# A six-phase graph network on one core: the order of high and low matrix products in the last four layers

## The chip, the core and the metric

The kernel runs on one core of a Trainium2 chip. The metric is the device time of one execution in microseconds (us), the median of several runs. The profile, and every row of the trace, comes from one execution of its own.

## What is computed

The input is a matrix x of 3327 rows and 256 features and a sparse, weighted adjacency matrix adj of 3327 × 3327, stored dense in float32. Each of four blocks normalizes x, takes the relu and adds a graph layer to x:

```
h = max(layernorm(x), 0);  x = x + L0(h)   # adj @ (h W) / degree, concatenated, times lin_W
h = max(layernorm(x), 0);  x = x + L1(h)   # adj' = tanh(adj * adj), top 700 a row; relu(adj' @ h2 + b)
h = max(layernorm(x), 0);  x = x + L2(h)   # relu(adj @ (sum over 32 experts) + node @ b)
h = max(layernorm(x), 0);  x = x + L3(h)   # three times: n = layernorm(relu(A @ h_i) + n), h_i+1 = n W + b
```

So adj is multiplied six times. The program calls these phases LAYER0, LAYER1, LAYER2, LAYER3A, LAYER3B and LAYER3C. The last four are the ones that the change touches.

## The kernel before, in words

Rows are padded to 26 tiles of 128. Each phase walks over the 26 row tiles of adj. For a tile it needs the sum over 26 blocks of 128 × 128 of adj, times the 256 features of those 128 rows. The blocks are held in two halves q = 0 and 1 of 13 blocks (`HB`). TensorE multiplies in a float32 form of less precision, so each number is cut in a high and a low part: HI is a copy of the raw half in that form, LO is raw minus HI. One tile has two sorts of products:

- the **high product** of a block: HI times [high part | low part] of the features, 512 columns wide, into the tile's PSUM bank (line 1453),
- the **low product** of a block: LO times the high part, 256 columns wide, into the first half of the same bank (line 1464).

`part(p, k, q, low)` (line 1426) issues the 13 products of one sort for one half. In the four last layers a tile's order on TensorE is: 13 high and 13 low for q = 0, 13 high for q = 1, then the `turn` of the tile before (two transposes, line 1499), in LAYER2 also a small product with the node's bias (line 1721), then 13 low for q = 1, and then `dense_a` of the tile before (six products of 256 columns, line 1520). LAYER3C has no turn and no dense product. The first tile of LAYER3A, 3B and 3C takes the turn and the dense product of the layer before in between, at places given by three tables (lines 1495 to 1497), and issues its last block apart, since the features of that block are made last.

What stands around TensorE, each on one queue that works in order, for a step k:

- SyncE loads the raw half of two tiles ahead (line 408) when the LO of the item four before it is made; in LAYER3C it also loads the old x.
- ScalarE (step, line 864): `cross` of tile k−1 copies the second half of its bank to CROSS once its last low product is done (line 598); `next_high` of tile k−2 (line 698); `hi` for tile k+1, q = 0 (line 587), which waits until the high products of tile k's same half are done; `row` and `turned` of k−1 (the high part HTHI of the turned tile); in LAYER2 `spill` (line 691), which issues a DMA of X of tile k−1 to DRAM, since its place is taken by the features of the next layer; `hi` for tile k+1, q = 1; in LAYER3C the output's DMA.
- VectorE (step, line 1361): `sums` of k−1 (main part plus CROSS, norm's statistics, line 971); `next_low` of k−2 (line 1098), which in LAYER2 waits for the landing of that tile's spill; `lo` for tile k, q = 1 (line 963); `scaled` of k−1, which makes ROW for the turn; `lo` for tile k+1, q = 0; `turned` of k−1 (HTLO); `dense` of k−1, which takes the dense product out of its bank.
- GpSimd makes one power, RSTD, for each tile.

Semaphores tie them. The two that the change moves are set in `part`, on the last product of each sort of a half:

```
mm.then_inc(hi_used, 1)    # after 13 high products: ScalarE may write this half of HI again
mm.then_inc(lo_used, 1)    # after 13 low products: VectorE may write this half of LO again
pe.wait_ge(lo_ready, RAW_PRIME + n + 1)    # ahead of the first low product
```

Of the kernel before, what the change touches and what calls it, by code (L numbers as in the profile page):

```python
# [23 lines left out]
P = 128  # L24
# [3 lines left out]
F = 256  # L28
# [3 lines left out]
TOP = 700  # L32
NBITS = 31
ONE = 4
HC = 2 * F + ONE
EPS = 1e-5
LAYER0, LAYER1, LAYER2, LAYER3A, LAYER3B, LAYER3C = range(6)
# [45 lines left out]
def beyond(value):  # L83

    return not isinstance(value, int) or value > 0
# [6 lines left out]
def build(nc, x, adjn, adjb, adjf, neigh_w, lin_wt, w_proj, b_proj, w_gcn, b_gcn, e_w1, e_w2, e_b, w1, b1, w2, b2, w3, b3,  # L92
          g1, be1, g2, be2, g3, be3, out):
    with ExitStack() as ctx:
# [211 lines left out]
        def lo_of(j):  # L306
            return H[:, j, F + ONE:HC]

# [53 lines left out]
        def both_parts(p, j):  # L362

            if p in IN_OTHER:
                return bass.AP(LOW_HIGH, j * F, [[away + T * F, P], [away, 2], [1, F]])
            return bass.AP(H, j * HC, [[T * HC, P], [F + ONE, 2], [1, F]])

# [1049 lines left out]
        def _(pe):  # L1417
# [8 lines left out]
            def part(p, k, q, low, between={}, blocks=(0, HB)):  # L1426


                n = 2 * T * p + 2 * k.t + q
                s = k.s  # L1430
                end = q == 1

                def cut_is_there(j):

                    if p and isinstance(k.t, int) and k.t == 0:
                        pe.wait_ge(*low_parts(p, q * HB + j))
                if not low:
                    pe.wait_ge(hi_ready, n + 1)
                    for j in range(*blocks):
                        if j in between:  # L1440
                            between[j]()
                        lhs = HI[:, q, j * P:(j + 1) * P]
                        b = q * HB + j
                        cut_is_there(j)
                        begin = q == 0 and j == 0
                        if p <= LAYER1:

                            w = F + 2 if p == LAYER0 else F
                            nc.tensor.matmul(pacc[s][:, 0:w], lhs, H[:, b, 0:w], start=begin, stop=False)  # L1449
                            mm = nc.tensor.matmul(pacc[s][:, 0:F], lhs, lo_of(b), start=False,  # L1450
                                                  stop=end and j == HB - 1)
                        else:
                            mm = nc.tensor.matmul(pacc[s][:, :], lhs, both_parts(p, b), start=begin,  # L1453
                                                  stop=end and j == HB - 1)
                    if blocks[1] == HB:
                        mm.then_inc(hi_used, 1)
                else:
                    w = F + 2 if p == LAYER0 else F
                    pe.wait_ge(lo_ready, RAW_PRIME + n + 1)
                    for j in range(*blocks):  # L1460
                        if j in between:
                            between[j]()
                        b = q * HB + j
                        mm = nc.tensor.matmul(pacc[s][:, 0:w], LO[:, q, j * P:(j + 1) * P],  # L1464
                                              H[:, b, 0:w] if p == LAYER0 else high_part(p, b),
                                              start=False, stop=False, skip_group_check=True)
                    if blocks[1] == HB:
                        mm.then_inc(lo_used, 1)

            def bias_row(p, k):  # L1470

# [20 lines left out]
                pe.wait_ge(over_ready, 1)  # L1492
                nc.tensor.matmul(pflag[0:2, 0:T], ONEB[:, :], OVER[:, :], start=True, stop=True).then_inc(over_summed, 1)

            TURN_AT = {LAYER1: 6, LAYER3A: 1, LAYER3B: 7, LAYER3C: 7}
            DENSE_AT = {LAYER1: 11, LAYER3A: 6}
            DENSE_LOW_AT = {LAYER3B: 3, LAYER3C: 3}

            def turn(p, k):
                n = T * p + k.t  # L1500
# [112 lines left out]
            for p in ALL:  # L1613
# [57 lines left out]
                def step(k):  # L1671
# [18 lines left out]
                    into_layer1 = p == LAYER0 and k is LAST  # L1690
                    if p == LAYER0 and beyond(k.t):
                        count(p, k)
                    part(p, k, 0, False, {5: over_sum} if into_layer1 else {})
                    part(p, k, 0, True)
                    if p == LAYER0 and not beyond(k.t):
# [5 lines left out]
                        turn(p, k.prev())  # L1701
                    if k.s == 1 and beyond(k.u):
                        dense_b(p, Tile(k.u - 1, 0))
                    if p in OVERLAP and not beyond(k.t):

                        most = (0, HB - 1)
                        turn_last, dense_last = lambda: turn(p - 1, LAST), lambda: dense_a(p - 1, LAST)
                        part(p, k, 1, False, {TURN_AT[p]: turn_last, DENSE_AT.get(p): dense_last}, most)
                        part(p, k, 1, True, {DENSE_LOW_AT.get(p): dense_last}, most)
                        part(p, k, 1, False, blocks=(HB - 1, HB))  # L1710
                        part(p, k, 1, True, blocks=(HB - 1, HB))
                        return
                    part(p, k, 1, False)
                    if beyond(k.t) and not into_layer1 and p != LAYER1:
                        turn(p, k.prev())
                    if p == LAYER2:

                        pe.wait_ge(ntt_ready, k.t + 1)
                        if not beyond(k.t):
                            pe.wait_ge(nbr_ready, 1)  # L1720
                        nc.tensor.matmul(pacc[k.s][:, 0:F], NTT[0:3 * K, :], NBR[0:3 * K, :], start=False, stop=False,
                                         skip_group_check=True)
                    part(p, k, 1, True)
                    if into_layer1:
                        general()
# [46 lines left out]
```

## Time and profile before

| | us |
|---|---|
| median of 3 runs | 2265.84 (2265.5 to 2266.84) |
| the profiled execution's own time | 2271.43 |
| its span, first to last instruction | 2269.6 |
| TensorE busy | 2232.8 (98%), 13749 products |
| VectorE busy | 1706.8 (75%) |
| ScalarE busy | 880.3 (39%) |
| GpSimd busy | 299.0 (13%) |
| mean granted clock of TensorE | 0.995 of full speed |

Products on TensorE overlap: a new one starts before the last has left the array, so the time of one product is longer than the step from one to the next. Steps are read here as the time between the starts of two groups, divided by the number of products. PE stands for TensorE, PEld for its weight loads, DVE for VectorE, ACT for ScalarE, POOL for GpSimd and SP for SyncE. A name with q (ACTq, SPq) is the engine's sequencer, which issues a DMA.

### The profile page before, as it was taken

The numbers are of one execution on the slowest core, as the hardware profiler recorded it, in microseconds if no ns is written. First come the engines' busy times: TensorE is split into PE (matmuls) and PEld (weight loads), VectorE is DVE, ScalarE is ACT, GpSimd is POOL, SyncE is SP. The second block draws the span as 40 slices with busy tenths as digits, with TensorE's granted clock in tenths as the row PEclk, the third lists the DMA queues.
The fourth block names the chain that finished last, engine by engine and source line by source line (L and its number), as shares of the span: only waits on it lengthen the run. The fifth ranks groups of instructions, "written<-read, shape, count | busy, mean of one in ns | idle before, by whom it ended". The sixth has DMA issues, their size and how long they took to land.

```text
span 2269.6 us, 42752 instructions
## 1 busy us (share of the span) xinstructions
PE 2232.8 (98%) x13749; PEld 1974.2 (87%) x13749; DVE 1706.8 (75%) x3450; ACT 880.3 (39%) x1148; POOL 299.0 (13%) x360
## 2 busy tenths in 40 slices
PE   8999999999999999999999999999999999999998
PEld 6899998999988888888888888888888888888887
DVE  6787878988876666666668666677777777778877
ACT  5444446777720000000003444444444444443332
POOL 5000002655500000000000000000000000002221
PEclk9999999999999999999999999999999999999999
DMA  3444443555410000000102554555555454556664
GB/s 139 145 150 150 150 150 111 177 166 179 136 49 19 10 19 10 19 19 10 70 0 78 182 174 162 192 168 179 165 166 181 162 173 161 177 170 218 219 210 135
DMA packets 63148, 292.25 MB, mean 129 GB/s; under 512 B 7296, under 2 KB 20704, under 8 KB 62944
## 3 DMA queue, kind: packets, MB, share of 16 engines
q1 hardware_dynamic: 52928, 282.09, 37.9%
q10 hardware_dynamic: 10144, 9.31, 1.3%
q8 instruction: 27, 0.44, 0.1%
q14 instruction: 49, 0.40, 0.1%
HBM read 284.56 MB, written 6.82 MB: 128 GB/s over the span
## 4 chain that ended last, share of the span: by engine, by line
PE 89%; DVE 3%; DMA 2%; issue 2%; ACT 1%; DVEq 0%; ACTq 0%; POOL 0%; POOLq 0%
PE bank L1422 29%; PE bank L1453 25%; PE bank L1464 19%; PE bank L1449 7%; PE bank L1450 7%; DMA adj_top<-X 2%; DVE LO L968 1%; PE bank L1511 1%; PE bank L1485 0%; ACT H L689 0%; PE bank L1540 0%; DVE RAW L960 0%; PE bank L1542 0%; DVE HTLO L1058 0%; PE bank L1475 0%
## 5 line engine op out<-in xcount | busy, mean ns | idle before, releaser
L1422 PE MATMUL bank<-EHI,H 128*128 128x512 f32 x1664 | 523.1, 395 | 2.7 <-DVE ACC L1281 2.2
L1281 DVE SCALAR_TENSOR_TENSOR ACC<-bank,NODE,ACC 128x256 f32<-128x256 f32 x806 | 352.2, 479 | 179.1 <-PE bank L1422 164.3
L1422 PEld LDWEIGHTS bank<-EHI,H 128*128 128x128 f32 x1664 | 313.4, 188 | 77.7 <-issue 2.6
L562 POOL TENSOR_TENSOR RSTD<-VE,HALF 128x1 f32 (+1 forms) x130 | 126.8, 976 | 1807.2 <-DVE VE L1014 1807.2
L1464 PE MATMUL bank<-H,LO 128*128 128x256 f32 (+1 forms) x2704 | 361.3, 284 | 0.0
L1464 PEld LDWEIGHTS bank<-H,LO 128*128 128x128 f32 x2704 | 340.3, 189 | 4.9
L596 ACT ACTIVATE HI<-RAW 128x1664 fp32r<-128x1664 f32 x156 | 248.7, 1595 | 230.9 <-PE bank L1453 134.4
L1453 PE MATMUL bank<-LOW_HIGH,HI 128*128 128x512 f32 x1352 | 333.3, 395 | 1.0 <-DVE LOW_HIGH L1103 1.0
L1453 PE MATMUL bank<-H,HI 128*128 128x512 f32 x1352 | 332.5, 395 | 0.7 <-DVE H L1103 0.7
L1449 PE MATMUL bank<-H,HI 128*128 128x258 f32 (+1 forms) x1326 | 327.7, 287 | 1.8 <-DVE H L1150 1.3
L1422 PE MATMUL bank<-ELO,H 128*128 128x512 f32 x832 | 328.2, 395 | 0.0
L1450 PE MATMUL bank<-H,HI 128*128 128x256 f32 x1326 | 321.0, 282 | 0.0
L968 DVE TENSOR_TENSOR LO<-RAW,HI 128x1664 fp32r<-128x1664 f32 x156 | 294.4, 1887 | 9.3 <-ACT HI L596 7.4
L1453 PEld LDWEIGHTS bank<-LOW_HIGH,HI 128*128 128x128 f32 x1352 | 246.8, 188 | 53.0 <-issue 1.4
L1453 PEld LDWEIGHTS bank<-H,HI 128*128 128x128 f32 x1352 | 246.4, 188 | 50.6 <-issue 0.8
L1449 PEld LDWEIGHTS bank<-H,HI 128*128 128x128 f32 x1326 | 252.1, 190 | 2.4 <-DVE H L1150 1.7
L1450 PEld LDWEIGHTS bank<-H,HI 128*128 128x128 f32 x1326 | 250.9, 189 | 0.0
L810 ACT ACTIVATE EHI<-EW 128x1024 fp32r<-128x1024 f32 x16 | 16.9, 1059 | 482.7 <-PE bank L1422 481.5
L1422 PEld LDWEIGHTS bank<-ELO,H 128*128 128x128 f32 x832 | 156.8, 188 | 35.9
L1464 PE MATMUL bank<-LOW_HIGH,LO 128*128 128x256 f32 x1352 | 180.7, 284 | 0.0
L1464 PEld LDWEIGHTS bank<-LOW_HIGH,LO 128*128 128x128 f32 x1352 | 174.0, 190 | 7.2
L596 ACT ACTIVATE HI<-RAWY 128x1664 fp32r<-128x1664 f32 x52 | 83.1, 1598 | 102.6 <-PE bank L1453 102.5
(180 smaller groups left out, 2556.5 us busy)
## 6 DMA issues: line engine op xcount, KB each, us to landing
RAW<-in_adjb SPq DMA_DIRECT2D x156, 832.0 KB, 4.5
RAWX<-in_adjb SPq DMA_DIRECT2D x52, 832.0 KB, 4.5
RAWY<-in_adjb SPq DMA_DIRECT2D x52, 832.0 KB, 4.6
RAWZ<-in_adjb SPq DMA_DIRECT2D x52, 832.0 KB, 4.5
EW<-in_e_w SPq DMA_DIRECT2D x16, 512.0 KB, 3.4
adj_top<-X ACTq DMA_DIRECT2D x26, 128.0 KB, 5.7
XL<-adj_top SPq DMA_DIRECT2D x26, 128.0 KB, 4.2
out<-XL ACTq DMA_DIRECT2D x26, 128.0 KB, 2.4
```

The lines of the kernel that those rows point to most:

```text
L562: nc.gpsimd.tensor_tensor(column(RSTD, k.t), column(VE, k.t), HALF[:, 0:1], ALU.pow).then_inc(rstd_done, 1)
L596: nc.scalar.activation(HI[:, q, :], raw_of(p, k, q), ACT.Copy).then_inc(hi_ready, 1)
L810: nc.scalar.activation(EHI[s][:, :, :], EW[:, s, :, :], ACT.Copy).then_inc(ehi_ready, 1)
L968: nc.vector.tensor_tensor(LO[:, q, :], raw_of(p, k, q), HI[:, q, :].bitcast(F32), ALU.subtract).then_inc(lo_ready, 1)
L1281: nc.vector.scalar_tensor_tensor(out=ACC[:, t, :], in0=source, scalar=column(NODE[:, t, :], 2 * i + k), in1=ACC[:, t, :], op0=ALU.mult, op ...
L1422: mm = nc.tensor.matmul(psum, lhs(l, a), rhs(r, a), start=a == 0 and i == 0, stop=a == C - 1 and i == 2)
L1449: nc.tensor.matmul(pacc[s][:, 0:w], lhs, H[:, b, 0:w], start=begin, stop=False)
L1450: mm = nc.tensor.matmul(pacc[s][:, 0:F], lhs, lo_of(b), start=False, stop=end and j == HB - 1)
L1453: mm = nc.tensor.matmul(pacc[s][:, :], lhs, both_parts(p, b), start=begin, stop=end and j == HB - 1)
L1464: mm = nc.tensor.matmul(pacc[s][:, 0:w], LO[:, q, j * P:(j + 1) * P], H[:, b, 0:w] if p == LAYER0 else high_part(p, b), start=False, stop= ...
L1511: mm = nc.tensor.transpose(pt[:, a * P:(a + 1) * P], ROW[:, a * P:(a + 1) * P], IDN[:, :])
```

## The change

In the four layers of `AFTER` (LAYER2, 3A, 3B, 3C) TensorE's order within a half is written anew by `both_products`: high products 0 to 3, then high product i and low product i − 4 in turn for i = 4 to 12, then low products 9 to 12. The wait for `lo_ready` stands behind high product 4. `hi_used` is still set by high product 12, `lo_used` by low product 12. Turn and node product (`rows`) move from behind high product 12 of q = 1 to ahead of its high product 9; in the first tiles the turn stands ahead of high product 1 (3A) or 6 (3B, 3C), the dense product ahead of high product 6 or 11. `part` loses the branch that served these layers.

```diff
--- before.py
+++ after.py
@@ -32,6 +32,7 @@
 TOP = 700
 NBITS = 31
 ONE = 4
+LAG = 4
 HC = 2 * F + ONE
 EPS = 1e-5
 LAYER0, LAYER1, LAYER2, LAYER3A, LAYER3B, LAYER3C = range(6)
@@ -1443,15 +1444,9 @@
                         b = q * HB + j
                         cut_is_there(j)
                         begin = q == 0 and j == 0
-                        if p <= LAYER1:
-
-                            w = F + 2 if p == LAYER0 else F
-                            nc.tensor.matmul(pacc[s][:, 0:w], lhs, H[:, b, 0:w], start=begin, stop=False)
-                            mm = nc.tensor.matmul(pacc[s][:, 0:F], lhs, lo_of(b), start=False,
-                                                  stop=end and j == HB - 1)
-                        else:
-                            mm = nc.tensor.matmul(pacc[s][:, :], lhs, both_parts(p, b), start=begin,
-                                                  stop=end and j == HB - 1)
+                        w = F + 2 if p == LAYER0 else F
+                        nc.tensor.matmul(pacc[s][:, 0:w], lhs, H[:, b, 0:w], start=begin, stop=False)
+                        mm = nc.tensor.matmul(pacc[s][:, 0:F], lhs, lo_of(b), start=False, stop=end and j == HB - 1)
                     if blocks[1] == HB:
                         mm.then_inc(hi_used, 1)
                 else:
@@ -1467,6 +1462,36 @@
                     if blocks[1] == HB:
                         mm.then_inc(lo_used, 1)
 
+            def both_products(p, k, q, between={}, blocks=(0, HB)):
+
+                n = 2 * T * p + 2 * k.t + q
+                lag = min(LAG, blocks[1] - blocks[0])
+
+                def high(j):
+                    if isinstance(k.t, int) and k.t == 0:
+                        pe.wait_ge(*low_parts(p, q * HB + j))
+                    mm = nc.tensor.matmul(pacc[k.s][:, :], HI[:, q, j * P:(j + 1) * P], both_parts(p, q * HB + j),
+                                          start=q == 0 and j == 0, stop=q == 1 and j == HB - 1)
+                    if j == HB - 1:
+                        mm.then_inc(hi_used, 1)
+
+                def low(j):
+                    mm = nc.tensor.matmul(pacc[k.s][:, 0:F], LO[:, q, j * P:(j + 1) * P], high_part(p, q * HB + j),
+                                          start=False, stop=False, skip_group_check=True)
+                    if j == HB - 1:
+                        mm.then_inc(lo_used, 1)
+
+                pe.wait_ge(hi_ready, n + 1)
+                for i in range(blocks[0], blocks[1] + lag):
+                    if i in between:
+                        between[i]()
+                    if i < blocks[1]:
+                        high(i)
+                    if i == blocks[0] + lag:
+                        pe.wait_ge(lo_ready, RAW_PRIME + n + 1)
+                    if i >= blocks[0] + lag:
+                        low(i - lag)
+
             def bias_row(p, k):
 
                 if p == LAYER1:
@@ -1492,9 +1517,9 @@
                 pe.wait_ge(over_ready, 1)
                 nc.tensor.matmul(pflag[0:2, 0:T], ONEB[:, :], OVER[:, :], start=True, stop=True).then_inc(over_summed, 1)
 
-            TURN_AT = {LAYER1: 6, LAYER3A: 1, LAYER3B: 7, LAYER3C: 7}
-            DENSE_AT = {LAYER1: 11, LAYER3A: 6}
-            DENSE_LOW_AT = {LAYER3B: 3, LAYER3C: 3}
+            TURN_AT = {LAYER1: 6, LAYER3A: 1, LAYER3B: 6, LAYER3C: 6}
+            DENSE_AT = {LAYER1: 11, LAYER3A: 6, LAYER3B: 11, LAYER3C: 11}
+            ROWS_AT = 9
 
             def turn(p, k):
                 n = T * p + k.t
@@ -1690,6 +1715,28 @@
                     into_layer1 = p == LAYER0 and k is LAST
                     if p == LAYER0 and beyond(k.t):
                         count(p, k)
+                    if p in AFTER:
+                        both_products(p, k, 0)
+                        if p in L3 and not beyond(k.t):
+                            both_products(p, k, 1, {TURN_AT[p]: lambda: turn(p - 1, LAST),
+                                                    DENSE_AT[p]: lambda: dense_a(p - 1, LAST)}, (0, HB - 1))
+                            both_products(p, k, 1, {}, (HB - 1, HB))
+                            return
+
+                        def rows():
+                            if beyond(k.t):
+                                turn(p, k.prev())
+                            if p == LAYER2:
+
+                                pe.wait_ge(ntt_ready, k.t + 1)
+                                if not beyond(k.t):
+                                    pe.wait_ge(nbr_ready, 1)
+                                nc.tensor.matmul(pacc[k.s][:, 0:F], NTT[0:3 * K, :], NBR[0:3 * K, :], start=False,
+                                                 stop=False, skip_group_check=True)
+                        both_products(p, k, 1, {ROWS_AT: rows})
+                        if beyond(k.t):
+                            dense_a(p, k.prev())
+                        return
                     part(p, k, 0, False, {5: over_sum} if into_layer1 else {})
                     part(p, k, 0, True)
                     if p == LAYER0 and not beyond(k.t):
@@ -1701,25 +1748,9 @@
                         turn(p, k.prev())
                     if k.s == 1 and beyond(k.u):
                         dense_b(p, Tile(k.u - 1, 0))
-                    if p in OVERLAP and not beyond(k.t):
-
-                        most = (0, HB - 1)
-                        turn_last, dense_last = lambda: turn(p - 1, LAST), lambda: dense_a(p - 1, LAST)
-                        part(p, k, 1, False, {TURN_AT[p]: turn_last, DENSE_AT.get(p): dense_last}, most)
-                        part(p, k, 1, True, {DENSE_LOW_AT.get(p): dense_last}, most)
-                        part(p, k, 1, False, blocks=(HB - 1, HB))
-                        part(p, k, 1, True, blocks=(HB - 1, HB))
-                        return
                     part(p, k, 1, False)
                     if beyond(k.t) and not into_layer1 and p != LAYER1:
                         turn(p, k.prev())
-                    if p == LAYER2:
-
-                        pe.wait_ge(ntt_ready, k.t + 1)
-                        if not beyond(k.t):
-                            pe.wait_ge(nbr_ready, 1)
-                        nc.tensor.matmul(pacc[k.s][:, 0:F], NTT[0:3 * K, :], NBR[0:3 * K, :], start=False, stop=False,
-                                         skip_group_check=True)
                     part(p, k, 1, True)
                     if into_layer1:
                         general()
```

## Rows read from the trace of the kernel before

**Rows 1.** First line of the page.

```profile
span 2269.6 us, 42752 instructions
```

**Rows 2.** Table by stretch: us, busy time by engine (instructions), clock, DMA; LAYER2; the sum.

```profile
1221.80:1493.30 271.50, 267.85 (x1604) 235.56 (x1605) 185.10 (x405) 129.76 (x180) 15.36 (x25) 1.00 0.53 175
...
sum 1040.30, PE 1033.24 PEld 904.60 DVE 788.18 ACT 463.75 POOL 107.42; mean PE 258.31 PEld 226.15 DVE 197.04 ACT 115.94 POOL 26.85
```

**Rows 3.** Timeline, LAYER3A, a tile and the next: start, us, engine, line, operation.

```profile
1555.27 3.20 PE L1453 MATMUL bank<-LOW_HIGH,HI 128*128 128x512 f32 x13
...
1556.05 0.43 DVE L995 TENSOR_TENSOR SUM<-bank,CROSS 128x256 f32<-128x256 f32 x1
...
1558.30 1.71 PE L1464 MATMUL bank<-LOW_HIGH,LO 128*128 128x256 f32 x13
...
1559.22 1.88 DVE L968 TENSOR_TENSOR LO<-RAW,HI 128x1664 fp32r<-128x1664 f32 x1
...
1559.85 3.19 PE L1453 MATMUL bank<-LOW_HIGH,HI 128*128 128x512 f32 x13
...
1563.58 1.59 ACT L596 ACTIVATE HI<-RAWZ 128x1664 fp32r<-128x1664 f32 x1
...
1564.66 0.39 PE L1422 MATMUL bank<-WHI,HTHI 128*128 128x256 f32 x2
...
1565.06 0.37 ACT L605 ACTIVATE CROSS<-bank 128x256 f32<-128x256 f32 x1
...
1565.34 3.20 PE L1453 MATMUL bank<-LOW_HIGH,HI 128*128 128x512 f32 x13
...
1569.02 1.88 DVE L968 TENSOR_TENSOR LO<-RAWZ,HI 128x1664 fp32r<-128x1664 f32 x1
```

**Rows 4.** Timeline, LAYER2, a late spill and what waits for it.

```profile
1384.33 0.33 SPq L412 DMA_DIRECT2D RAWZ<-in_adjb  x1
...
1386.14 10.52 SPq L412 DMA_DIRECT2D RAW<-in_adjb  x2
...
1386.34 0.34 ACTq L696 DMA_DIRECT2D adj_top<-X  x1
...
1393.88 0.48 DVE L1103 SCALAR_TENSOR_TENSOR LOW_HIGH<-R,DINV,LOW_HIGH  x1 [2.48 <-DMA adj_top<-X]
1394.28 1.88 DVE L968 TENSOR_TENSOR LO<-RAW,HI 128x1664 fp32r<-128x1664 f32 x1
```

**Rows 5.** The spill's tile, LAYER2 from its third tile on.

```profile
DMA to landing us min/median/max: 4.3/5.8/7.2
```

**Rows 6.** Timeline, LAYER2, an early spill.

```profile
1460.01 0.38 PE L1511 MATMUL bank<-IDN,ROW 128*128 128x128 f32 x2
...
1460.63 0.35 ACTq L696 DMA_DIRECT2D adj_top<-X  x1
1460.83 0.33 SPq L412 DMA_DIRECT2D RAWY<-in_adjb  x1
...
1465.88 0.49 DVE L1103 SCALAR_TENSOR_TENSOR LOW_HIGH<-R,DINV,LOW_HIGH  x1 [0.17 <-issue]
```

**Rows 7.** Groups of instructions on the page: count, busy us, mean ns, idle before.

```profile
L1464 PEld LDWEIGHTS bank<-LOW_HIGH,LO 128*128 128x128 f32 x1352 | 174.0, 190 | 7.2
```

**Rows 8.** Timeline, LAYER3C, end of a tile and the next.

```profile
2114.00 1.71 PE L1464 MATMUL bank<-LOW_HIGH,LO 128*128 128x256 f32 x13
2114.27 1.60 ACT L596 ACTIVATE HI<-RAW 128x1664 fp32r<-128x1664 f32 x1 [2.98 <-PE bank L1453]
...
2115.54 3.19 PE L1453 MATMUL bank<-LOW_HIGH,HI 128*128 128x512 f32 x13
2115.82 0.38 ACT L605 ACTIVATE CROSS<-bank 128x256 f32<-128x256 f32 x1
...
2116.24 0.42 DVE L995 TENSOR_TENSOR SUM<-bank,CROSS 128x256 f32<-128x256 f32 x1 [0.37 <-ACT CROSS L605]
...
2118.86 1.89 DVE L968 TENSOR_TENSOR LO<-RAW,HI 128x1664 fp32r<-128x1664 f32 x1
```

## The prediction

> **What bounds the kernel now.** I read the page first: the span is 2269.6 us [rows 1]. The profiled execution took 2271.43 us and the median of the runs is 2265.84 us, 5.6 us less; I work out a difference from the trace and put it on the median. The table by stretch comes next: cut at the first product of each of the four layers and at the last one's end, it gives 1040.30 us, of which TensorE is idle for 1040.30 − 1033.24 = 7.1 us [rows 2]. So the whole stretch is TensorE's, and an edit of its order that adds no faster product can return about 7 us at most.
>
> The timeline of one tile of LAYER3A shows what the change touches. I count from a tile's first high product (1555.27). Thirteen high products take 3.03 us, .233 each; thirteen low ones 1.55 us, .119 each; the second half starts at 4.58, the dense product at 9.39 (1564.66), the next tile at 10.07 [rows 3]. VectorE makes LO for the second half inside that tile: it ends at 1559.22 + 1.88, which is 5.83 after the start, and in the tile after at 1569.02 + 1.88, 5.56 after its start. Today it is needed only after the second half's thirteen high products, 4.58 + 3.03 = 7.61. **This cover of some 1.8 us is what the change spends.**
>
> LAYER2 has a longer chain. LO waits there on VectorE behind `next_low`, and that waits for the spill of X, the DMA that ScalarE issues after the turn of the tile before. In the late kind of tile the spill is issued at 1386.34, .20 behind SP's second load of adjacency (1386.14), and VectorE stands 2.48 us for it [rows 4]. Over the layer it lands after 4.3 to 7.2 us, median 5.8 [rows 5]. In the early kind the spill is issued .20 ahead of the second load (1460.63, 1460.83), and `next_low` at 1465.88 does not wait for it, so it took under 5.3 us [rows 6]. Today the lateness meets a wait that stands behind all thirteen high products.
>
> **The change, part by part.**
>
> *The same products in another order.* Nothing is added or removed. The 3.03 and the 1.55 us hold one passage from high to low and one back, so I count .352 per block either way: 0. As bounds: the dense product's six steps, also 256 columns wide, take .68 us, .113 each [rows 3]. If the 9 of 13 low products that now stand between high ones (9 × 208 halves = 1,872) came down to that, it is −11 us; as much the other way is +11.
> The Trainium skill ("TensorE: Matmul & The Clock Gate", Back-to-back issue gap) gives 262 cycles for 256 columns, 109 ns, where the load of weights does not count. By it the 1,872 would return about 19 us; the .119 of this trace, the passages included, is what I go by.
>
> *The wait for LO moves forward.* `low(0)` of a half now stands behind five high products: 4.58 + 5 × .233 = 5.75 in the second half. Behind its wait TensorE's queue holds the other eight high products, the turn, in LAYER2 the node product, and the dense product; ScalarE's HTHI, the spill and the next HI, and VectorE's HTLO wait for those. A wait that binds also shows the weight load of the product: one lasts .190 [rows 7], so between 0 and .19; I take .16 from LO's end to the first product.
>
> *HI is released later.* `hi_used` sits on the last high product. Thirteen low products stood behind it, now five, .60 us. In LAYER3C ScalarE starts HI .27 after the first product behind the last high one (2114.00, 2114.27), 1.27 before the tile ends at 2115.54 [rows 8]. Then: .60 − .27 = .33 before it, .94 later. CROSS stands behind HI on ScalarE and starts .11 before HI's end (1565.06 against 1563.58 + 1.59 [rows 3]), so 1.60 − .33 − .11 = 1.16 into the next tile, where it starts at .28 today; SUM follows .42 later, at 1.58 in place of .70. VectorE is in order, so LO shifts by the same .88: its end (2118.86 + 1.89, which is 5.21) becomes 6.09. Stall: 6.09 + .16 − 5.75 = .50 in each of 22 tiles (the first two and last two have other work on VectorE): **+11 us**, bounds 0 and 22 × .53 = 12.
> In LAYER3A and 3B the dense product follows: HI starts at 9.39 − .60 + .27 = 9.06 (8.31 today), ends at 10.65, CROSS starts .47 into the next tile and SUM at .89; it is at .78 today (1556.05). LO ends at 5.94; in the other tiles, 5.56 today, between 5.67 and 5.94. Stalls of .35, and of .08 to .35; mean .29 in 44 tiles: **+13 us**, bounds 0 and 16.
>
> *LAYER2's turn moves, and the spill with it.* From LO's end: .16, then L0 and four pairs (.119 + 4 × .352 = 1.53), the turn, and .62 later the spill (1460.01, 1460.63): 2.31. SP issues its first load .17 after LO's end (the two issues in the row of 1386.14 end at 1396.66, the second is .33 long; LO ends at 1394.28 + 1.88 = 1396.16) and the second 1.81 later (1384.33, 1386.14): 1.98. So the spill comes .33 behind the second load in every tile: every tile is of the late kind. The loop then closes: turn to spill .62, landing D, .34 to `next_low` (1386.34 + 7.2 against 1393.88), 2.28 to LO's end, 1.69 to the next turn: 4.93 + D. Issued .2 behind the load D was 7.2; the late ones lie between 5.8 and 7.2; I take 6.8, nearer to the row whose place is nearest. That is 11.73 us a tile, against 271.5 / 26 = 10.44 today [rows 2], over 23 tiles: **+30 us**. Bounds: D of 5.8 gives +7, of 7.2 +39. The 3.7 us that TensorE is idle in this layer today [rows 2] are within the 10.44; the new wait stands ahead of the turn, so what it delays next is the spill itself.
>
> *First tiles and the turn elsewhere.* In LAYER3A's first tile two low products (2 × .119) slip ahead of the dense one; in 3B and 3C turn and dense change places with a few products. Each layer's tile 1 meets the new wait as well. Together +1 us, an estimate between 0 and 3. SP's loads keep their distance to LO's end, and GpSimd's queue is moved past nothing.
>
> **Sum:** 30 + 13 + 11 + 1 = +55 us; the profiled execution would become 2326 us, the median 2321.
>
> **Rivals.**
> *The spill keeps ahead.* If it lands in under 5.3 us whatever stands before it, LAYER2's loop is 4.93 + 5.3 = 10.2, TensorE bounds the layer and the 3.7 us that it is idle there [rows 2] return: −4 + 13 + 11 + 1 = +21, 2287 us. For it: .33 us is a thin margin, and the early kind exists. Against: a late TensorE makes the spill later, not earlier.
> *The cover is enough (faster).* Place: the wait at `low(0)` of the second half. It decides at LO's end 5.59 after the tile's start: LAYER3C (5.21) and every other tile of 3A (5.56) meet that today, so if ScalarE's later HI did not push SUM, and LAYER2's chain shortened, the kernel would stay TensorE's. Price: up to 7.1 us of idle time back, and up to 11 from shorter low products; middle −10, 2256 us. Against: CROSS starts right at HI's end in LAYER3A [rows 3], and with any D over 5.3 LAYER2's loop is longer than its tile. (The rule of the Trainium skill named above, "TensorE: Matmul & The Clock Gate", would make the 11 a 19.)
> *No difference:* gains and stalls cancel, 2266 us. It needs both halves of the sum to be wrong.
> *Worse:* the stalls of over 1 us in LAYER2 let TensorE's granted clock, 1.00 in this stretch [rows 2], fall, or D goes to its maximum: 2345 us and more.
>
> **How the numbers follow.** Chances: forecast .64 (2300 to 2342 by the bounds above), the spill ahead .15, worse .08, cover enough .08, no difference .05. The range 2284 to 2342 takes in the forecast's own bounds and the first rival, and leaves out about 2 in 10. A measurement of this kernel tells some 0.2% (4.5 us) from no change: slower .64 + .15 + .08 = .87, within .05, faster .08.
>
> **What would show it.** Right: in LAYER2 idle time of TensorE ahead of a low product, ended by LO, of about 1.4 us in each tile, SP's second load just ahead of each spill, VectorE waiting for the spill in every tile; in LAYER3C CROSS starting over 1 us into the tile and a TensorE idle time of .3 to .5 ended by LO; the waits for HTLO gone. Wrong: no such waits and tiles of 10.07 and 9.16 us as today; spills of under 5.3 us; or low steps between high ones well off .119.

## The result, and the profile after

The changed kernel takes 2309.35 us (median of 4 runs, 2307.88 to 2309.93) against 2265.79 (4 runs of the kernel before beside it, 2265.5 to 2266.84): a ratio of 1.0191, 95% interval 1.0178 to 1.0205, or +43.6 us. It is slower, as forecast, and lies within the range; the forecast of +55 us was 11 us too high.

The page's first line, beside [rows 1], and its chain that ended last, by line:

```profile
span 2308.0 us, 42752 instructions
...
PE bank L1423 27%; PE bank L1473 14%; PE bank L1479 9%; PE bank L1448 7%; PE bank L1449 7%; PE bank L1459 6%; DVE LO L969 6%; DMA adj_top<-X 5%; PE bank L1536 1%; DVE ST L1008 1%; DVE SUM L996 1%; DVE Y L1005 1%; DVE SUM L1002 1%; ACT CROSS L606 1%; ACTq L669 0%
```

The same 42752 instructions, and a longer chain through two things that are not TensorE: LO on VectorE (L969, 6%; L968 before, 1%) and the spill, `adj_top<-X` (5%; 2% before). The table by stretch says where. Layers are cut at the first high product of each (LAYER2, 3A, 3B, 3C); the columns are those of [rows 2]. After:

```profile
1215.40:1507.70 292.30, 271.38 (x1604) 233.42 (x1605) 186.05 (x405) 125.50 (x179) 15.35 (x25) 1.00 0.49 163
1507.70:1778.00 270.30, 268.70 (x1563) 228.58 (x1562) 206.62 (x414) 124.37 (x158) 19.00 (x26) 1.00 0.51 166
1778.00:2048.80 270.80, 267.58 (x1562) 229.09 (x1561) 208.03 (x417) 124.42 (x158) 18.73 (x26) 1.00 0.51 166
2048.80:2300.70 251.90, 245.63 (x1362) 205.31 (x1360) 190.41 (x367) 89.22 (x81) 54.31 (x26) 1.00 0.59 190
sum 1085.30, PE 1053.29 PEld 896.40 DVE 791.11 ACT 463.51 POOL 107.39; mean PE 263.32 PEld 224.10 DVE 197.78 ACT 115.88 POOL 26.85
```

The same view of the kernel before has 271.50 for LAYER2 and 1040.30 in all [rows 2], and 263.40, 265.40 and 240.00 for the three others. So LAYER2 grows by 20.8 us (271.5 to 292.3), LAYER3A 6.9, 3B 5.4, 3C 11.9: 45.0 in all. The granted clock is 1.00 in each row, so none of it is the clock's. The spans differ by less, 2308.0 − 2269.6 = 38.4: LAYER2 begins 6.4 us earlier in the profiled execution after (1215.4 against 1221.8), in code that the change leaves alone. The last section says why. For that reason **single layers are compared here by their stretch, not by the span.**

What PE waits for in these four layers (us in total, times, longest), after:

```profile
PE bank L1479 <- DVE LO L969: 25.9, 44, 1.6
```

and before:

```profile
PE bank L1422 <- DVE HTLO L1058: 3.8, 8, 0.9
```

The wait for HTLO is gone and one of low products for LO has come, 44 times: 22 in LAYER2 (20.8 us) and 22 in LAYER3C. The list counts from the modelled end of the product before, so it shows 25.9 of the 45 us, and none of the short pauses of 3A and 3B. Starts of products show them all. Three tiles of the timeline after, from LAYER2, 3A and 3C (high products L1473, low L1479, CROSS L606, SUM L996, turn L1536):

```profile
1415.68 9.88 SPq L413 DMA_DIRECT2D RAW<-in_adjb  x2
...
1416.01 0.34 ACTq L697 DMA_DIRECT2D adj_top<-X  x1
...
1422.78 0.48 DVE L1104 SCALAR_TENSOR_TENSOR LOW_HIGH<-R,DINV,LOW_HIGH  x1 [1.24 <-DMA adj_top<-X]
...
1423.18 1.88 DVE L969 TENSOR_TENSOR LO<-RAW,HI 128x1664 fp32r<-128x1664 f32 x1
...
1425.12 0.38 PE L1479 MATMUL bank<-H,LO 128*128 128x256 f32 x1 [0.86 <-DVE LO L969]
...
1426.74 0.38 PE L1536 MATMUL bank<-IDN,ROW 128*128 128x128 f32 x2
...
1427.03 0.33 SPq L413 DMA_DIRECT2D RAWY<-in_adjb  x1
...
1427.36 0.35 ACTq L697 DMA_DIRECT2D adj_top<-X  x1
...
1592.00 1.33 PE L1473 MATMUL bank<-LOW_HIGH,HI 128*128 128x512 f32 x5
...
1592.49 0.36 ACT L606 ACTIVATE CROSS<-bank 128x256 f32<-128x256 f32 x1
...
1596.05 1.88 DVE L969 TENSOR_TENSOR LO<-RAW,HI 128x1664 fp32r<-128x1664 f32 x1
...
2147.25 1.32 PE L1473 MATMUL bank<-LOW_HIGH,HI 128*128 128x512 f32 x5
...
2148.44 0.36 ACT L606 ACTIVATE CROSS<-bank 128x256 f32<-128x256 f32 x1
...
2148.83 0.42 DVE L996 TENSOR_TENSOR SUM<-bank,CROSS 128x256 f32<-128x256 f32 x1 [0.83 <-ACT CROSS L606]
...
2151.45 1.89 DVE L969 TENSOR_TENSOR LO<-RAW,HI 128x1664 fp32r<-128x1664 f32 x1
...
2151.83 1.31 PE L1473 MATMUL bank<-LOW_HIGH,HI 128*128 128x512 f32 x5
...
2153.40 0.39 PE L1479 MATMUL bank<-LOW_HIGH,LO 128*128 128x256 f32 x1 [0.26 <-DVE LO L969]
...
2153.62 0.39 PE L1473 MATMUL bank<-LOW_HIGH,HI 128*128 128x512 f32 x1
...
2153.85 0.28 PE L1479 MATMUL bank<-LOW_HIGH,LO 128*128 128x256 f32 x1
...
2153.97 0.39 PE L1473 MATMUL bank<-LOW_HIGH,HI 128*128 128x512 f32 x1
...
2156.88 1.33 PE L1473 MATMUL bank<-LOW_HIGH,HI 128*128 128x512 f32 x5
```

Read **LAYER3C** from 2147.25. CROSS starts 1.19 into the tile, SUM 1.58, LO ends at 2151.45 + 1.89, which is 6.09. The first low product comes .06 later (2153.40) and the high one after it another .22 (2153.62), where the next such step takes .12 (2153.85 to 2153.97); .06 + .10 is the .16 of restart. The tile lasts 9.63 (to 2156.88); it took 9.16 before. **LAYER3A**, from 1592.00: CROSS at .49, LO's end at 5.93; tiles of 10.3 to 10.4 in place of 10.07.

**LAYER2** is a closed loop. The spill of 1416.01 stands .33 behind SP's second load (1415.68); `next_low` follows its landing at 1422.78; LO ends at 1425.06, the low product starts at 1425.12, the turn at 1426.74, and the next spill at 1427.36, again .33 behind SP's load of 1427.03. From spill to spill: 11.35 us. Of the 24 spills from 1235 us on, 21 are issued .32 to .34 behind the second load, two .07 and .19 behind it, and the last one .07 ahead of the next. The view of the spill's tile over them:

```profile
  DVE LOW_HIGH L1104: 29.1, 23
...
DMA to landing us min/median/max: 5.8/6.4/7.1
```

The landing was 4.3 to 7.2, median 5.8, before [rows 5]; now the short ones are gone, and VectorE waits 23 times, 29.1 us. Before it waited 16 times, 23.5 us, but the wait for LO stood behind all thirteen high products then, and TensorE's own wait, for HTLO, came to 3.8 us in all.

### The profile page after: what moved, and what is told of

It is laid out like the page before. It is cut to its first block, busy times and chain, and to the rows that moved or that the text cites. A ratio compares the mean times of both kernels' runs of the same rounds, so it can differ in the third digit from the quotient of the medians.

```text
span 2308.0 us, 42752 instructions
## 1 busy us (share of the span) xinstructions
PE 2248.2 (97%) x13749; PEld 1961.6 (85%) x13749; DVE 1709.2 (74%) x3450; ACT 880.0 (38%) x1148; POOL 299.2 (13%) x360
## 4 chain that ended last, share of the span: by engine, by line
PE 72%; DVE 11%; DMA 5%; issue 4%; ACT 2%; ACTq 1%; DVEq 1%; POOL 0%; POOLq 0%
PE bank L1423 27%; PE bank L1473 14%; PE bank L1479 9%; PE bank L1448 7%; PE bank L1449 7%; PE bank L1459 6%; DVE LO L969 6%; DMA adj_top<-X 5%; PE bank L1536 1%; DVE ST L1008 1%; DVE SUM L996 1%; DVE Y L1005 1%; DVE SUM L1002 1%; ACT CROSS L606 1%; ACTq L669 0%
## 5 line engine op out<-in xcount | busy, mean ns | idle before, releaser
L1473 PE MATMUL bank<-LOW_HIGH,HI 128*128 128x512 f32 x1352 | 436.4, 397 | 1.5 <-DVE LOW_HIGH L1104 1.5
L1473 PE MATMUL bank<-H,HI 128*128 128x512 f32 x1352 | 436.6, 397 | 0.9 <-DVE H L1104 0.9
L1479 PE MATMUL bank<-H,LO 128*128 128x256 f32 x1352 | 315.8, 284 | 22.6 <-DVE LO L969 20.8
L1479 PE MATMUL bank<-LOW_HIGH,LO 128*128 128x256 f32 x1352 | 315.3, 283 | 6.1 <-DVE LO L969 5.1
L969 DVE TENSOR_TENSOR LO<-RAW,HI 128x1664 fp32r<-128x1664 f32 x156 | 294.2, 1886 | 8.1 <-ACT HI L597 6.2
L1473 PEld LDWEIGHTS bank<-LOW_HIGH,HI 128*128 128x128 f32 x1352 | 246.8, 188 | 51.2 <-issue 1.9
L1473 PEld LDWEIGHTS bank<-H,HI 128*128 128x128 f32 x1352 | 246.9, 188 | 46.3 <-issue 1.1
L1479 PEld LDWEIGHTS bank<-H,LO 128*128 128x128 f32 x1352 | 232.7, 188 | 50.8 <-DVE LO L969 43.9
L1479 PEld LDWEIGHTS bank<-LOW_HIGH,LO 128*128 128x128 f32 x1352 | 231.8, 188 | 34.5 <-DVE LO L969 27.0
L1459 PE MATMUL bank<-H,LO 128*128 128x258 f32 (+1 forms) x1352 | 180.3, 283 | 0.0
```

Source lines behind the costliest of these rows:

```text
L969: nc.vector.tensor_tensor(LO[:, q, :], raw_of(p, k, q), HI[:, q, :].bitcast(F32), ALU.subtract).then_inc(lo_ready, 1)
L1473: mm = nc.tensor.matmul(pacc[k.s][:, :], HI[:, q, j * P:(j + 1) * P], both_parts(p, q * HB + j), start=q == 0 and j == 0, stop=q == 1 and ...
L1479: mm = nc.tensor.matmul(pacc[k.s][:, 0:F], LO[:, q, j * P:(j + 1) * P], high_part(p, q * HB + j), start=False, stop=False, skip_group_chec ...
```

## The experiments

Two questions: does LAYER2's time hang on the place of the spill among SP's loads, and is the rest of the layers' loss the late release of HI that reaches LO through CROSS, or the order itself? The layers of every kernel, from the table by stretch (us):

| kernel | LAYER2 | 3A | 3B | 3C | sum |
|---|---|---|---|---|---|
| before | 271.5 | 263.4 | 265.4 | 240.0 | 1040.3 |
| after | 292.3 | 270.3 | 270.8 | 251.9 | 1085.3 |
| e1_lag13 | 265.7 | 272.2 | 274.9 | 239.6 | 1052.4 |
| e2_lag6 | 266.7 | 266.1 | 268.3 | 240.6 | 1041.6 |
| e10_lag5 | 284.5 | 265.3 | 266.8 | 243.8 | 1060.4 |
| e3_cross_first | 285.5 | 265.4 | 266.2 | 242.0 | 1059.1 |
| e6_release_only | 269.6 | 265.0 | 266.4 | 240.6 | 1041.6 |
| e4_load_behind | 269.2 | 270.0 | 271.1 | 252.1 | 1062.5 |
| e7_cross_spill | 269.1 | 265.5 | 266.1 | 241.6 | 1042.3 |
| e9_lag6_turn11 | 267.1 | 263.9 | 265.2 | 240.6 | 1036.8 |
| e8_before_spill | 265.5 | 263.3 | 265.0 | 240.2 | 1034.0 |

Ratios below are to the kernel before on the same chip, with the 95% interval.

**e1_lag13: all low products behind the high ones again, but the turn stays ahead of high product 9.**

```diff
-LAG = 4
+LAG = 13
```

> The changed kernel with a lag of 13 in place of 4: the low products stand behind all 13 high ones again, only the turn keeps its new place ahead of high product 9. Theory (the wait for LO at low product 0 is the cost): LO's deadline goes back to 7.6 us after the tile's start, so no wait for LO is left in any of the four layers, LAYER3C is back at 9.16 us a tile and LAYER2 at about 10.3. But the turn now stands at 4.58 + 9 x .233 = 6.68, and ROW is made at about 7.07 in LAYER3A and 3B: a new wait of .3 to .5 in 44 tiles, some 18 us. Together 2281 us (2274 to 2288). Rival (alternation itself, or the turn's new place, is harmless or the whole cost): 2263 if the turn's place costs nothing, 2309 if nothing of the cost is the deadline's.

Measured: 2282.21 us, 1.0083 (1.0066 to 1.0099). The waits for LO are gone, LAYER3C is back, and LAYER2 is 5.8 us faster than before: the turn stands four high products earlier, and so the spill is issued earlier, in most tiles .2 to .8 ahead of the second load. It does not land sooner after its issue (3.9 to 7.0 us, median 6.0). But 3A and 3B are slow for another reason, here in the list of PE's waits:

```profile
PE bank L1536 <- DVE ROW L1043: 12.4, 25, 1.2
```

With all low products at the end of a half, TensorE comes to the early turn before VectorE has made ROW: 272.2 + 274.9 − 263.4 − 265.4 = 18.3 us. So the move of the turn alone has a price in 3A and 3B, which the order of the changed kernel hides (its own list has .7 us for this wait).

**e2_lag6: the low products follow six blocks behind.**

```diff
-LAG = 4
+LAG = 6
```

> The changed kernel with a lag of 6 in place of 4. LO's deadline in the second half moves from 5.75 to 4.58 + 7 x .233 = 6.21, seven low products in place of five stand behind the last high one, so HI and CROSS come .24 earlier, and in LAYER2 the spill comes about 1.5 us behind LO's end, ahead of the second load at 1.98. Theory: no wait for LO in LAYER3A, 3B and 3C (LO ends at 5.5 to 5.9), spills of about 5 us and tiles of about 10.3 in LAYER2; a small wait of the turn for ROW (.1 to .2 in every other tile of 3A and 3B, 4 us). 2268 us (2262 to 2275). Rival (the alternation of high and low products itself costs, about the same for any lag below 13): 2295 to 2309. Rival (the spill is as slow ahead of the second load as behind it): LAYER2 keeps most of its 21 us, 2285.

Measured: 2270.68 us, 1.0022 (1.0011 to 1.0033), 2.7 over the number expected. LAYER3C is at 240.6 and LAYER2 at 266.7, where the spills land after 3.4 to 6.2, median 5.4. Two blocks more of cover take back 43.7 of the 45.0 us, in an order that still alternates. 3A and 3B stay 2.7 and 2.9 above the kernel before, with a wait for ROW ahead of the turn (3.2 us, 8 times); LAYER2 is 4.8 below it.

**e10_lag5: five blocks behind.**

```diff
-LAG = 4
+LAG = 5
```

> The changed kernel with a lag of 5. LO's deadline is 4.58 + 6 x .233 = 5.98, HI and CROSS come .12 sooner than at lag 4, the turn comes .12 + 3 x .352 behind low product 0. Theory (thresholds, not shares): in LAYER3C LO ends at 5.97 and a wait of .05 to .1 stays; in 3A and 3B LO ends at 5.9 or sooner, no wait for LO, the turn at 7.16 just meets ROW; in LAYER2 the spill comes 1.9 us behind LO's end and the second load 1.98, so it stands a little ahead and lands in about 5 us: nearly all is back, 2271 us (2266 to 2282; if the spill falls behind in some tiles, up to 10 more). Rival (the cost goes down by equal shares with the lag, from 2309 at 4 to 2271 at 6): 2290.

Measured: 2287.39 us, 1.0105 (1.0087 to 1.0122): above the 2266 to 2282 expected, inside the 10 us more allowed for spills that fall behind, and nearer to the rival's 2290 (equal shares) than to 2271. By layers it is not equal shares: 3C gets back 8.1 of its 11.9 us and LAYER2 (284.5) 7.8 of 20.8, little more than it got at a lag of four in e3 below. Its timeline:

```profile
1365.28 10.79 SPq L413 DMA_DIRECT2D RAW<-in_adjb  x2
1365.28 0.37 ACTq L697 DMA_DIRECT2D adj_top<-X  x1
...
1373.29 0.48 DVE L1104 SCALAR_TENSOR_TENSOR LOW_HIGH<-R,DINV,LOW_HIGH  x1 [2.47 <-DMA adj_top<-X]
```

The spill was issued level with the second load (in most tiles .01 to .02 ahead of it) and landed as late as one behind it: 3.9 to 7.6, median 6.3. What failed is the expected lead of some .1 us over the load: being level is not being ahead. Most of LAYER2's loss goes between a lag of five and one of six.

**e4_load_behind: SP's second load of a tile in LAYER2 waits until the spill is issued.**

```diff
                     sp.wait_ge(lo_ready, n + 1)
+                    if p == LAYER2 and q == 0:
+                        sp.wait_ge(spilled, n + 1)
...
                     act.dma_start(adjf[k.t, :, 0:F], X[:, k.t, :]).then_inc(x_out, 16)
+                    act.sem_inc(spilled, 2)
```

> The changed kernel, and in LAYER2 SyncE holds each tile's second load of adjacency back until ScalarE has issued the spill, some .3 to .4 us. Everything else stays, the spill's own place too. Theory (the spill is slow because it stands behind the second load): spills land after 4.3 to 5.3 us, LAYER2's loop falls to 4.93 + 5 = 9.9, under the tile's own 10.25, and the layer goes from 292 to about 268 us: 2285 us (2281 to 2292). Rival (the spill takes 6.5 us in this phase whatever stands ahead of it, or LAYER2's wait is the early deadline alone): 2309, spills of about 6.5 us.

Measured: 2292.81 us, 1.0122 (1.0104 to 1.0139), .8 over the upper end. LAYER2 itself fell as expected, 292.3 to 269.2, and the other layers kept the changed kernel's times. In the profiled execution (2293.13 us) what makes the whole miss its range lies ahead of LAYER2, which starts at 1221.45 here and at 1215.40 in the changed kernel's. The spill, .6 ahead of the second load:

```profile
1281.47 0.34 ACTq L701 DMA_DIRECT2D adj_top<-X  x1
...
1282.08 8.02 SPq L416 DMA_DIRECT2D RAW<-in_adjb  x2
...
1287.31 0.48 DVE L1109 SCALAR_TENSOR_TENSOR LOW_HIGH<-R,DINV,LOW_HIGH  x1 [0.30 <-issue]
```

and its landing in the view of its tile:

```profile
DMA to landing us min/median/max: 2.3/2.6/6.0
```

`next_low` no longer waits for it. The orders of TensorE, ScalarE and VectorE are those of the changed kernel, so **LAYER2's loss comes through the landing of the spill: at 2.6 us in place of 6.4 the same order takes 23.1 us less.** TensorE alone needs 265.5 us there (e8 below); 3.7 us above that stay, 1.3 of them in the layer's first tile. The new order is still part of the cause, as it puts the wait for LO ahead of the turn: the kernel before has spills as late as 7.2 us and takes only 6.0 us more than e8. And the test moved the load by .9 us, from .33 ahead of the spill to .6 behind it; what a smaller step would do it does not show.

**e3_cross_first: in 3A, 3B and 3C ScalarE copies CROSS of tile k−1 ahead of HI for q = 1 of tile k.**

```diff
-                        hi(p, k.next(), 1)
                         return
                     if old:
                         cross(p, k.prev())
+                    if p in L3:
+                        hi(p, k, 1)
...
                     if new:
-                        hi(p, k.next(), 1)
+                        if p not in L3:
+                            hi(p, k.next(), 1)
```

> The changed kernel, and in LAYER3A to 3C ScalarE takes CROSS of the tile before ahead of the second half's HI, where it stood behind it. The order on TensorE and VectorE is unchanged. Theory (HI's later release pushes CROSS, SUM and so LO): LAYER3C goes from 9.64 us a tile back to 9.16, 11 us less; in 3A and 3B LO ends at 5.84 and 5.56 again, a wait of .15 to .2 stays in every other tile, 8 us less. 2290 us (2285 to 2296), LAYER2 unchanged at 292 us. Rival (the early deadline alone makes the wait, CROSS has nothing to do with it): 2309, LAYER3C unchanged at 252 us.

Measured: 2287.77 us, 1.0100 (1.0081 to 1.0118). LAYER3C's timeline:

```profile
2150.48 1.32 PE L1475 MATMUL bank<-LOW_HIGH,HI 128*128 128x512 f32 x5
2150.76 0.39 ACT L606 ACTIVATE CROSS<-bank 128x256 f32<-128x256 f32 x1 [3.58 <-PE bank L1481]
2151.04 1.59 ACT L597 ACTIVATE HI<-RAW 128x1664 fp32r<-128x1664 f32 x1
...
2153.80 1.89 DVE L971 TENSOR_TENSOR LO<-RAW,HI 128x1664 fp32r<-128x1664 f32 x1
```

CROSS is back at .28 of the tile, LO ends at 5.21, as before [rows 8], though HI is released as late as in the changed kernel and low product 0 stands where the change put it. 3C falls to 242.0, 3A to 265.4, 3B to 266.2: of the 24.2 us of these layers 4.8 are left. LAYER2 was expected unchanged at 292 and took 285.5, 6.8 less, with the same code in that layer; its spills landed after a median of 6.2 in place of 6.4. Why they did was not tried. It began 4.4 us later than in the changed kernel's profile, so the total's place inside its range is partly luck.

**e6_release_only: the kernel before, with HI released by low product 7, five low ones behind it, as late as in the changed kernel.**

```diff
-                    if blocks[1] == HB:
+                    if blocks[1] == HB and (p not in AFTER or blocks[0] > 0):
                         mm.then_inc(hi_used, 1)
...
+                        if p in AFTER and blocks == (0, HB) and j == HB - 6:
+                            mm.then_inc(hi_used, 1)
```

> The kernel before, and in the last four layers hi_used is set by low product 7 in place of high product 12, so five low products stand between HI's release and the end of the half, as in the changed kernel. LO's deadline stays at 7.6. Theory (only the two together cost: the late release pushes CROSS and LO to about 6.1 in LAYER3C, the early deadline of 5.75 makes that a wait): CROSS starts 1.1 us into LAYER3C's tiles, LO ends at about 6.1, and no time is lost: 2265 us (2261 to 2269), LAYER3C at 240 us. Rival (the later release costs by itself, whatever the deadline): LAYER3C at 250 us, 2285.

Measured: 2268.95 us, 1.0015 (1.0005 to 1.0024). In LAYER3C:

```profile
2133.30 3.19 PE L1453 MATMUL bank<-LOW_HIGH,HI 128*128 128x512 f32 x13
2134.48 0.36 ACT L605 ACTIVATE CROSS<-bank 128x256 f32<-128x256 f32 x1
...
2137.50 1.89 DVE L968 TENSOR_TENSOR LO<-RAW,HI 128x1664 fp32r<-128x1664 f32 x1
...
2140.91 1.35 PE L1464 MATMUL bank<-LOW_HIGH,LO 128*128 128x256 f32 x10
```

CROSS at 1.18, LO's end at 6.09, both just as late as after the change, but low product 0 comes at 7.61 (2140.91), 1.52 after LO: the layer takes 240.6. With e3 this splits the 24.2 us that 3A to 3C lose: the late release alone, with the wait behind thirteen high products, costs 3.2 us, and the early wait alone, with CROSS first, 4.8. **Most of the loss needs the two together.** The 1.6 and 1.0 us that 3A and 3B lose here were not followed up.

**e7_cross_spill: the changed kernel with e3's order, and in LAYER2 the spill issued ahead of ScalarE's HTHI.**

```diff
                         row(p, k.prev())
-                        turned(p, k.prev())
                         spill(p, k.prev())
+                        turned(p, k.prev())
```

> The changed kernel with both cures: ScalarE takes CROSS ahead of the second half's HI in LAYER3A to 3C, and in LAYER2 issues the spill ahead of the copy HTHI, which waits for the turn, so some 1.5 us sooner and ahead of SP's second load. TensorE's order is that of the change. Theory (the two causes are apart and add): LAYER2 at about 269 us as with the load held back, 3A at 265, 3B at 266, 3C at 242, together 43 us less than the changed kernel less what the alternation itself costs: 2269 us (2264 to 2276). Rival (one cause hides behind the other, or the alternation costs some us by itself): 2280 or more.

Measured: 2271.18 us, 1.0026 (1.0014 to 1.0038), the layers 2.0 above the kernel before. The spill now has the first load .6 ahead and the second 1.5 behind it and lands after 3.9 to 5.6, median 4.4; LAYER2 takes 269.1. Both cures together return 43.0 of the 45.0 us in the changed order.

**e9_lag6_turn11: e2's order with the turn ahead of high product 11 in 3A and 3B.**

```diff
-LAG = 4
+LAG = 6
...
-                        both_products(p, k, 1, {ROWS_AT: rows})
+                        both_products(p, k, 1, {ROWS_AT if p == LAYER2 else 11: rows})
```

> The changed kernel with a lag of 6, and in LAYER3A and 3B the turn ahead of high product 11 in place of 9 (LAYER2 keeps 9). Theory: LO's deadline is met, the turn comes at 7.7 and no longer waits for ROW, the spill still goes out ahead of the second load; LAYER2 at 267 us, 3A at 263.5, 3B at 265.5, 3C at 240.5, so the alternation as such costs and brings nothing: 2261 us against 2265 (2258 to 2265). Rival (alternating costs a few ns for each passage between high and low, 7 of 13 low products in each of 208 halves): 2266 to 2270, with tiles of 10.1 us or more in 3A.

Measured: 2265.57 us, 0.9996 (0.9985 to 1.0006), .6 over the upper end: no difference from the kernel before. Its three later layers stand to those of before at +.5, −.2 and +.6 us. In LAYER3A its tiles take 10.08 us, against 10.07 before and the 10.1 or more of the rival, whose 2266 the total just misses. With the waits covered the alternating order costs and returns next to nothing.

**e8_before_spill: the kernel before, with the spill in LAYER2 issued ahead of ScalarE's HTHI** (e7's diff for LAYER2, alone, in the old order).

> The kernel before, TensorE's order untouched, and in LAYER2 ScalarE issues the spill right after ROW, ahead of HTHI, which waits for the turn: some 2 us sooner and ahead of SP's second load. Theory (the spill's place is what LAYER2's lateness hangs on): spills land in about 4.5 us, next_low never waits, the waits for HTLO go, LAYER2 takes 266 us in place of 271.5, the other layers are unchanged: 2260 us against 2265 (2257 to 2263). Rival (the wait for the spill is hidden in the kernel before): no change, LAYER2 at 271 us.

Measured: 2260.62 us, 0.9973 (0.9961 to 0.9984): **faster than both kernels**, by 6.6 us against the 2267.22 of the kernel before that ran beside it. The spill is ahead of both loads:

```profile
1373.77 0.38 ACTq L696 DMA_DIRECT2D adj_top<-X  x1
1373.88 0.33 SPq L412 DMA_DIRECT2D RAWZ<-in_adjb  x1
...
1375.68 0.33 SPq L412 DMA_DIRECT2D RAW<-in_adjb  x1
```

It lands after 1.7 to 5.9, median 3.3, and LAYER2 is TensorE's from end to end, 265.49 us busy of 265.49:

```profile
1215.36:1480.85 265.49, 265.49 (x1605) 234.93 (x1605) 186.05 (x405) 127.30 (x180) 15.71 (x25) 1.00 0.53 180
```

So nearly all that these four layers had to give lay behind one small transfer: 6.0 of 6.3 us came from LAYER2. That is more than the 3.7 us which LAYER2's row counts as idle, as its busy time fell too, from 267.85 to 265.49: busy time held some waiting.

## Why the prediction was right, and where it was off

*What bounds the kernel, and the 7 us that an order can return at most.* Not contradicted: the best new order, e9, is 3.5 us under the kernel before in these layers (1036.8 against 1040.3), and e8, which keeps TensorE's order, 6.3 (1034.0). But idle time is no strict bound, as LAYER2 in e8 shows.

*The same products in another order, 0, between −11 and +11.* Right: a pair still takes .35 (2153.62 is followed by the next high product at 2153.97), and e9 shows 0 within .6 us in each of the three later layers. The 19 us that the Trainium skill's figure would give ("TensorE: Matmul & The Clock Gate", Back-to-back issue gap) did not come: here the low steps between high ones took .12, not .109.

*HI released later, LAYER3C +11.* Right by each link: CROSS at 1.19 (forecast 1.16), SUM 1.58 (1.58), LO's end 6.09 (6.09), restart .16 (.16), layer +11.9. e3 and e6 each take away one half of the chain, and most of the loss goes.

*LAYER3A and 3B +13.* Right: +12.3; LO's end at 5.93 against 5.94 in the tile shown.

*LAYER2 +30: this is the step that was off, the term's size.* It measured +20.8, 19.5 of it behind the layer's first tile. The mechanism was right in each link: the spill .33 behind the second load, 2.28 from `next_low` to LO's end, 1.69 to the turn (1.68 above), .62 to the spill, so 4.93 + D. The value of D, the landing, was not: I took 6.8, "nearer to the row whose place is nearest", and the median is 6.4. With it the loop is 11.33 us, and (11.33 − 10.44) × 23 = 20.5. One row of 7.2 was given too much weight against a view with a median of 5.8; the middle of the bounds, 6.5, was the better reading. That term explains 9 of the 11 us by which the whole was too high. The run of e3, 6.8 us shorter in this layer with a median of 6.2, shows how far small differences in D carry.

*First tiles +1.* Between the starts of their first high products, the first tiles of the four layers grew by 1.3 (LAYER2, 9.35 to 10.64), .5, .1 and .6 us, 2.5 in all: within the 0 to 3, and more than the 1. These 2.5 us are part of the layers' figures above.

*The checks that it named.* VectorE waits for the spill in 23 tiles and the waits for HTLO are gone, as said. The idle time of "about 1.4 us" in LAYER2 came out at 20.8 / 22 = .95, with the smaller D; in LAYER3C the list shows .23 on average (25.9 − 20.8 over 22), under the .3 to .5 named, though the tile did lose .47: the list starts from a modelled end, and the loss is read from the starts.

*The range.* The 2300 to 2342 do not follow from the bounds as stated. With D alone at its bounds the sum is +32 to +64, 2298 to 2330; with every term at its bounds, the reordering kept at 0, it is +7 to +70, 2273 to 2336.

*The rivals.* "The spill keeps ahead" fell: no landing under 5.8 us. e2 shows what it describes, one block of cover further than e10. "The cover is enough" and "no difference" fell with 44 waits for LO. "Worse" fell: the clock stayed at 1.00 through all four layers.

## What to carry to other kernels

Cover that looks idle is spent twice when one edit moves a wait forward and a release back: add both shifts along the chain before you compare with the deadline. Where a loop closes over a small DMA, ask first which large loads were issued just ahead of it on other queues; here one load issued .9 us later against it was worth 23 us in a layer (e4). A kernel whose bound engine is busy 99% of a stretch has little more than the rest to give, so look for the rest directly (e8) and not for a new order of the work.

## What the hardware showed that was not expected

**How late a 128 KB transfer lands can hang on tenths of a microsecond in the order of issue, over different queues.** Landing of the spill, medians, by its place among SP's two loads of 832 KB:

- .33 behind the second load 6.4 us (after), level with it 6.3 (e10);
- .1 to .8 ahead of the second load, 1 to 2 behind the first: 5.4 (e2), 5.9 (e9) and 6.0 (e1). e2 and e9 have the same code in LAYER2, so .5 of this differs between two executions;
- 1.5 ahead of the second load, .6 behind the first: 4.4 (e7); .6 ahead and 2.1 behind: 2.6 (e4);
- ahead of both: 3.3 (e8). This is the median of two sorts: in 11 tiles the first load follows .24 to .28 behind the spill, and it lands after 1.7 to 1.8 us; in 11 it follows .10 to .11 behind, and it lands after 3.1 to 4.0.

So a place ahead of a load alone does not make a landing short, and the count of loads ahead does not tell it either: 2.6 with one ahead is less than 3.1 to 4.0 with none. The two sorts of e8 alternate from tile to tile; that some other difference between such tiles plays a part is not excluded. The Trainium skill ("DMA: Bandwidth & Descriptors", Issuing engines are not separate DMA queues) says that transfers of all issuing engines run on the same 16 DMA engines and interleave; the traces agree, as a spill of ScalarE's queue lands after 2.6 or 6.4 us by where a load of SyncE's stands (e4, after). How the 16 engines share the bytes out was not measured.

**TensorE's clock fell to half in some executions of the same code.** Two stretches ahead of LAYER2 (us, busy time by engine, granted clock as the third number from the end), before:

```profile
366.00:382.00 16.00, 14.02 (x77) 12.55 (x76) 11.42 (x25) 10.34 (x24) 0.34 (x1) 0.79 0.18 60
648.00:664.00 16.00, 13.78 (x54) 10.81 (x53) 11.45 (x28) 1.89 (x3) 0.00 (x0) 0.89 0.21 56
```

and after:

```profile
366.00:382.00 16.00, 13.64 (x96) 12.06 (x97) 14.04 (x26) 12.53 (x25) 0.00 (x0) 1.00 0.17 54
648.00:664.00 16.00, 14.62 (x64) 11.57 (x63) 14.46 (x36) 0.42 (x1) 0.00 (x0) 1.00 0.12 33
```

The program is the same there, and at the first stretch the execution after is some .9 us ahead in it. TensorE got 77 products done in this stretch in the execution before and 96 after. From 373.4 to 380.2 us the clock of the execution before stood at 0.50, 1.2 of 2.4 GHz. In the 7.40 us ahead of that TensorE did 37 products and was busy for 5.96 us. The execution after did the same 37 products from 365.12 to 372.50, busy for 5.95 of 7.38 us, and its clock stayed at 1.00 behind them. So what TensorE did just ahead does not tell the two apart. With a third such fall near 78 us this is where LAYER2's later start, 1221.8 against 1215.4, comes from; e4 has two of the falls (0.79 and 0.89 in these stretches) and starts at 1221.45, e8 has none and starts at 1215.36. Medians of these kernels shift by some microseconds for that, so a difference below 5 us is read here from the stretches. What sets the fall off in one execution and not in the next was not tried.
